# A graph network on one core: node-number scatters spread over five stages, edge counts moved forward, attention factors spread by 16-bit products of three exact parts, and weighing moved to ScalarE

## The diff under test

`number_nodes` holds the scatters of node numbers and is called in five places: 48 scatters behind the gathers of A1, 116 in M1, 64 in Y1, 48 behind the gathers of A2, and 116 in M2 (NT is 392). In the first layer the chain that makes the edge counts' reciprocals (a scan, its carry between rows, a reciprocal) moves from the end of A1 to a place before the wait for the gathers. Both factors are split into three 16-bit parts each (copy, subtract, copy, subtract, copy) and stored as such; in the sum stages they are spread by products of 16-bit operands whose 12 rows hold the three parts of the four heads, so the product adds the parts up again in 32 bits. The weighing of the messages goes from one VectorE instruction per block to 16 ScalarE instructions per block, each of 32 columns with its scale from a column of the weights. The diff is cut to these.

```diff
@@ -1087,6 +1087,17 @@
             flow(pe, B_THEN_A, (1, turn), (0, multiply))
+def number_nodes(pool, R, sem, tiles):
+    for t in range(*tiles):
+        pool.indirect_dma_start(out=R.node_dram, out_offset=bass.IndirectOffsetOnAxis(ap=R.place[:, t // 4, t % 4:t % 4 + 1], axis=0),
+                                in_=R.node[:, t // 4, t % 4:t % 4 + 1], in_offset=None,
+                                bounds_check=NPOS - 1, oob_is_err=False).then_inc(sem, 16)
+    pool.wait_ge(sem, 16 * (tiles[1] - tiles[0]))
 class Attention:
@@ -1098,7 +1109,7 @@
         self.msg, self.weights = sb("msg", [P, ET, RW]), sb("weights", [P, ET, HEADS])
-def attend_weights(nc, C, R, T, name, rows, w_in, factors, share_out):
@@ -1108,7 +1119,8 @@
     with Stage(nc, name) as st:
         kp = st.sb("kp", [ER, EL + 2], BF16)
         kf, kb, x, es, t1, mx, lin, loop, edge = (st.sb(n, [ER, EL]) for n in ("kf", "kb", "x", "es", "t1", "mx", "lin", "loop", "edge"))
-        factored, f_stored = st.sem("factored"), st.sem("f_stored")
+        parts = st.sb("parts", [ER, 6, EL], BF16)
+        factored, f_stored, numbered = st.sem("factored"), st.sem("f_stored"), st.sem("numbered")
         part = st.sb("part", [P, 8, HEADS, EC])
         parted = st.sem("parted")
         krow, lrow, crow, ccol = st.sb("krow", [1, ER]), st.sb("lrow", [1, ER]), st.sb("crow", [1, ER + 1]), st.sb("ccol", [ER, 1])
@@ -1124,7 +1136,6 @@
         loaded = [st.sem(f"loaded{i}") for i in range(DEEP)]
         block = st.block()
         tiles = -(-E // P)
-        n_scans = 5 if share_out is not None else 4
         @block.gpsimd
         def _(pool):
@@ -1133,6 +1144,7 @@
                 pool.indirect_dma_start(out=T.msg[:, t, :], out_offset=None, in_=rows,
                                         in_offset=bass.IndirectOffsetOnAxis(ap=R.src[:, t:t + 1], axis=0),
                                         bounds_check=NPOS - 1, oob_is_err=False).then_inc(gathered, 16)
+            number_nodes(pool, R, numbered, numbered_tiles)
         @block.sync
@@ -1146,14 +1158,16 @@
                 sp.dma_start(wide[at.slot(DEEP)][:, :], block_t(w_in, at + AB)).then_inc(loaded[at.slot(DEEP)], 16)
             flow(sp, [("B", BB)], (0, load))
-            sp.wait_ge(factored, 1)
-            for i, v in enumerate((edge, loop)):
-                sp.dma_start(factors[i, :, :].rearrange("h (c e) -> (h c) e", e=EL), v[:, :]).then_inc(f_stored, 16)
             if share_out is not None:
                 sp.wait_ge(share_ready, 1)
-                sp.dma_start(share_out[0, 0:SLOTS].rearrange("(c e) -> c e", e=EL), lin[0:EC, :]).then_inc(share_stored, 16)
+                sp.dma_start(share_out[0, 0:SLOTS].rearrange("(c e) -> c e", e=EL), edge[0:EC, :]).then_inc(share_stored, 16)
+            sp.wait_ge(factored, 1)
+            for i in range(2):
+                for k in range(3):
+                    sp.dma_start(factors[i, k, :, :].rearrange("h (c e) -> (h c) e", e=EL), parts[:, 3 * i + k, :]).then_inc(f_stored, 16)
+            if share_out is not None:
                 sp.wait_ge(share_stored, 16)
-            sp.wait_ge(f_stored, 32)
+            sp.wait_ge(f_stored, 96)
         @block.tensor
         def _(pe):
@@ -1176,18 +1190,20 @@
                 pe.matmul(col_ps[0:ER, 0:1], crow[0:1, shift:shift + ER], C.ones[0:1, 0:1], start=True, stop=True).then_inc(carried, 1)
             carry(0, kb, t1, 0, 1)
+            n = 1
+            if share_out is not None:
+                carry(1, kf, t1, EL - 1, 0)
+                n = 2
             pe.wait_ge(parted, 8)
             spread(l_ps, lambda j: chunks(part, j, 0), l_turned)
-            carry(1, t1, mx, EL - 1, 0)
-            carry(2, kb, t1, 0, 1)
+            carry(n, t1, mx, EL - 1, 0)
+            carry(n + 1, kb, t1, 0, 1)
             pe.wait_ge(w_ready, 1)
             pe.wait_ge(d_used, 1)
             for j in range(8):
                 ins = pe.transpose(d_ps[j // 4][:, j % 4 * P:j % 4 * P + ER], x[:, j * P:(j + 1) * P], C.ident[0:ER, 0:ER])
             ins.then_inc(w_turned, 1)
-            carry(3, kf, t1, EL - 1, 0)
-            if n_scans == 5:
-                carry(4, kf, t1, EL - 1, 0)
+            carry(n + 2, kf, t1, EL - 1, 0)
         @block.scalar
         def _(act):
@@ -1262,40 +1278,49 @@
             halves(lambda b, s: dve.tensor_tensor(es[:, s], es[:, s], s_ps[b][0:ER, :], ALU.add))
             leak(es)
+            n = 1
+            if share_out is not None:
+                link(dve.memset(mx[:, :], 1.0))
+                link(dve.tensor_tensor_scan(t1[:, :], keep, mx[:, :], 0.0, ALU.mult, ALU.add))
+                settle(1, kf, False, ALU.mult, ALU.add, 0.0, t1[:, :], t1)
+                link(dve.reciprocal(t1[:, :], t1[:, :]))
+                link(dve.scalar_tensor_tensor(out=edge[:, :], in0=nxt, scalar=0.0, in1=t1[:, :], op0=ALU.is_equal, op1=ALU.mult))
+                dve.sem_inc(share_ready, 1)
+                n = 2
             link(dve.tensor_scalar(lin[:, :], keep, BIG, -BIG, ALU.mult, ALU.add))
             dve.wait_ge(l_turned, 1)
             halves(lambda b, s: dve.tensor_tensor(x[:, s], x[:, s], l_ps[b][0:ER, :], ALU.add))
             leak(x)
             link(dve.tensor_tensor_scan(mx[:, :], lin[:, :], x[:, :], -BIG, ALU.add, ALU.max))
             link(dve.tensor_scalar(t1[:, :], kf[:, :], BIG, -BIG, ALU.mult, ALU.add))
-            settle(1, t1, False, ALU.add, ALU.max, -BIG, mx[:, :], mx)
+            settle(n, t1, False, ALU.add, ALU.max, -BIG, mx[:, :], mx)
             link(dve.tensor_tensor(loop[:, :], mx[:, :], es[:, :], ALU.max))
-            fill(2, lambda b, s: loop[:, s], mx[:, :])
+            fill(n + 1, lambda b, s: loop[:, s], mx[:, :])
             link(dve.tensor_tensor(x[:, :], x[:, :], mx[:, :], ALU.subtract))
             link(dve.tensor_tensor(es[:, :], es[:, :], loop[:, :], ALU.subtract))
             dve.sem_inc(subtracted, 2)
             dve.wait_ge(exped, 2)
             dve.sem_inc(w_ready, 1)
             link(dve.tensor_tensor_scan(t1[:, :], keep, x[:, :], 0.0, ALU.mult, ALU.add))
-            settle(3, kf, False, ALU.mult, ALU.add, 0.0, t1[:, :], t1)
+            settle(n + 2, kf, False, ALU.mult, ALU.add, 0.0, t1[:, :], t1)
             link(dve.tensor_tensor(t1[:, :], t1[:, :], es[:, :], ALU.add))
             link(dve.tensor_scalar(t1[:, :], t1[:, :], 0.5, None, ALU.max))
             link(dve.reciprocal(t1[:, :], t1[:, :]))
+            if share_out is not None:
+                dve.wait_ge(share_stored, 16)
             link(dve.scalar_tensor_tensor(out=edge[:, :], in0=nxt, scalar=0.0, in1=t1[:, :], op0=ALU.is_equal, op1=ALU.mult))
             link(dve.tensor_tensor(loop[:, :], edge[:, :], es[:, :], ALU.mult))
             link(dve.tensor_tensor(loop[:, :], loop[:, :], nxt, ALU.add))
+            for i, v in enumerate((edge, loop)):
+                for k in range(3):
+                    link(dve.tensor_copy(parts[:, 3 * i + k, :], v[:, :]))
+                    if k < 2:
+                        link(dve.tensor_tensor(v[:, :], v[:, :], parts[:, 3 * i + k, :], ALU.subtract))
             dve.sem_inc(factored, 1)
-            if n_scans == 5:
-                link(dve.memset(lin[:, :], 1.0))
-                link(dve.tensor_tensor_scan(t1[:, :], keep, lin[:, :], 0.0, ALU.mult, ALU.add))
-                settle(4, kf, False, ALU.mult, ALU.add, 0.0, t1[:, :], t1)
-                link(dve.reciprocal(t1[:, :], t1[:, :]))
-                link(dve.scalar_tensor_tensor(out=lin[:, :], in0=nxt, scalar=0.0, in1=t1[:, :], op0=ALU.is_equal, op1=ALU.mult))
-                dve.sem_inc(share_ready, 1)
-
-
-def attend_sum(nc, C, R, T, name, factors, w_in, out, which, part):
+def attend_sum(nc, C, R, T, name, factors, w_in, out, which, tiles):
@@ -1306,8 +1331,8 @@
         tmp = [st.sb(f"tmp{i}", [P, W]) for i in range(2)]
         res = [st.sb(f"res{i}", [P, W]) for i in range(DEEP)]
         wm = [st.sb(f"wm{i}", [P, 4, D]) for i in range(DEEP)]
-        fac = [st.sb(f"fac{i}", [HEADS, 2, W]) for i in range(DEEP)]
-        head = st.sb("head", [HEADS, D])
+        fac = [st.sb(f"fac{i}", [3 * HEADS, 2, W], BF16) for i in range(DEEP)]
+        head_f, head = st.sb("head_f", [3 * HEADS, D]), st.sb("head", [3 * HEADS, D], BF16)
         low = st.sb("low", [P, 1])
         mv, fin = st.sb("mv", [P, 2]), st.sb("fin", [P, 4])
         m_ps, a_ps, b_ps = ([st.bank(f"{n}{i}") for i in range(2)] for n in ("m", "a", "b"))
@@ -1323,18 +1348,13 @@
         @block.gpsimd
         def _(pool):
-            pool.memset(head[:, :], 0.0).then_inc(head0, 1)
-            pool.wait_ge(head0, 1)
-
-            pool.affine_select(out=head[:, :].rearrange("p (h f) -> p h f", h=HEADS), in_=head[:, :].rearrange("p (h f) -> p h f", h=HEADS),
-                               compare_op=ALU.not_equal, fill=1.0, base=0, pattern=[[-1, HEADS], [0, FH]],
-                               channel_multiplier=1).then_inc(head_set, 1)
```

(55 more changed lines are left out.)

## The computation

```python
src = concatenate([edge_index[0], loops]); dst = concatenate([edge_index[1], loops])
def _gat(x, src, dst, W, a_src, a_dst, b):           # H = 4 heads of 32 features
    xw = (x @ W).reshape(n, H, FH)
    al_s = einsum('nhf,hf->nh', xw, a_src); al_d = einsum('nhf,hf->nh', xw, a_dst)
    e = leaky_relu(al_s[src] + al_d[dst], 0.2)
    m = segment_max(e, dst); ee = exp(e - m[dst]); den = segment_sum(ee, dst)
    alpha = ee / den[dst]
    return segment_sum(alpha[:, :, None] * xw[src], dst).reshape(n, H * FH) + b
h = elu(_bn(_gat(x, src, dst, W1, ...), g1, beta1))
h = elu(_bn(_gat(h, src, dst, W2, ...), g2, beta2))
# later, in the convolution
cnt = segment_sum(ones, dst); inv_cnt = 1 / maximum(cnt, 1)
aggr = segment_sum(msg, dst) * inv_cnt
```

## Where the time went without the edit

| | before |
|---|---|
| median of 3 runs | 6876.05 us (6871.62 to 6881.04) |
| time of the profiled execution | 6873.26 us |
| its span | 6871.5 us |
| M1, weighted sum of layer 1 (3248 to 3525 us) | 277 us |
| Y1, projection between the layers (3525 to 3746 us) | 221 us |
| A2, weights of layer 2 (3746 to 4064 us) | 318 us |
| M2, weighted sum of layer 2 (4064 to 4340 us) | 276 us |
| mean busy share of the DMA engines, A2's gathers | 0.35 |
| TensorE's granted clock, M1 and M2 | 0.50 |
| TensorE's granted clock, Y1 | 0.96 |

### Profiler output for the unedited kernel

How to read it: one execution, slowest core, us unless ns; L and a number is a source line. 1 busy time by engine, 2 the same in 40 slices (tenths; PEclk the granted TensorE clock), 3 DMA queues, 4 the chain that set the end, 5 groups by cost and what they waited for, 6 DMA issues and landing times. The chain is left out here.

```text
span 6871.5 us, 87731 instructions
## 1 busy us (share of the span) xinstructions
PE 4877.9 (71%) x17676; PEld 2707.8 (39%) x17676; DVE 4032.1 (59%) x10592; ACT 2767.0 (40%) x5430; POOL 4421.9 (64%) x4556
## 2 busy tenths in 40 slices
PE   6102666999999987701977039467989967699996
PEld 1002444554454545500345013244546534344443
DVE  7200113777788877723878149685557767555554
ACT  0000113645546447700036000593247734466664
POOL 4776777775771754374731757576657678567777
PEclk6555556999999999955569555557999988899998
DMA  2002666655656559941879338698989967522221
GB/s 54 1 1 88 206 206 196 200 165 186 202 175 221 186 163 376 358 124 45 129 206 352 85 70 141 202 323 297 372 288 367 348 210 225 180 79 95 95 93 64
DMA packets 893602, 1266.47 MB, mean 184 GB/s; under 512 B 156362, under 2 KB 392683, under 8 KB 893224
## 3 DMA queue, kind: packets, MB, share of 16 engines
q1 hardware_dynamic: 779592, 1082.97, 48.7%
q0 software_dynamic: 113760, 180.91, 9.4%
HBM read 643.58 MB, written 621.04 MB: 184 GB/s over the span
## 5 line engine op out<-in xcount | busy, mean ns | idle before, releaser
L1133 POOL DMA_INDIRECT att_msg<-table_rw,place_src x392 | 400.0, 1021 | 364.8 <-DVE att_msg L1213 239.8
L608 DVE TENSOR_TENSOR T_xh<-T_p,lin_b 128x512 f32<-128x512 f32 x98 | 67.8, 692 | 828.3 <-PE T_p L590 828.3
L1334 POOL DMA_INDIRECT node_dram<-place_node,place x392 | 402.7, 1027 | 138.1 <-issue 138.1
L583 PE MATMUL T_t<-ident,T_xh 128*128 128x128 f32 x392 | 109.1, 434 | 515.4 <-DMA T_xh<-in_x 515.4
L619 POOL DMA_INDIRECT table_xh<-T_xh,place x392 | 381.4, 973 | 135.8 <-issue 110.4
L2118 POOL DMA_INDIRECT out_x<-F_out,place_node x392 | 392.2, 1001 | 111.5 <-issue 110.6
L1460 ACT ACTIVATE Y_elu_ex<-Y_x,place_bn 128x512 f32<-128x512 f32 x196 | 160.9, 821 | 636.2 <-DMA Y_x<-turned_b 320.2
L836 DVE SCALAR_TENSOR_TENSOR G_cand<-G_hn_,gate_b,G_r 128x512 f32<-128x512 f32 x294 | 220.7, 751 | 282.8 <-issue 186.7
L2137 PE MATMUL F_h<-F_x4T,ffn 128*128 128x512 f32 x784 | 373.8, 608 | 9.2 <-DMA F_x3T<-turned_d 9.2
L2175 ACT ACTIVATE F_hid<-F_h,ffn_b 128x512 f32<-128x512 f32 x392 | 269.5, 688 | 262.0 <-PE F_h L2137 260.2
L689 POOL DMA_INDIRECT G_msg<-table_rb,place_src x200 | 238.2, 1191 | 212.5 <-PE G_m L727 119.7
(11 more groups left out here) (362 smaller groups left out, 14610.8 us busy)
## 6 DMA issues: line engine op xcount, KB each, us to landing
turned_a<-G_out SPq DMA_DIRECT2D x196, 256.0 KB
table_ra<-G_rows_o SPq DMA_DIRECT2D x196, 256.0 KB
table_rw<-N_out SPq DMA_DIRECT2D x98, 264.0 KB
table_rw<-Y_out SPq DMA_DIRECT2D x98, 264.0 KB, 4.1
turned_c<-M_res SPq DMA_DIRECT2D x100, 256.0 KB
Y_x<-turned_c SPq DMA_DIRECT2D x100, 256.0 KB
C_part<-share SPq DMA_DIRECT2D x100, 256.0 KB
table_rb<-T_xh SPq DMA_DIRECT2D x98, 256.0 KB
```

The source lines that it names most:

```text
L1133: pool.indirect_dma_start(out=T.msg[:, t, :], out_offset=None, in_=rows, in_offset=bass.IndirectOffsetOnAxis(ap=R.src[:, t:t + 1], axis=0) ...
L1334: pool.indirect_dma_start(out=R.node_dram, out_offset=bass.IndirectOffsetOnAxis(ap=R.place[:, b, q:q + 1], axis=0), in_=R.node[:, b, q:q + ...
```

## Expected

GpSimd's scatters were taken to end the sum stages. Sum stages -114, projection +22, attention stages -2 and +11, making constants +2 gave -81 us, so 6795 us, with 6750 to 6850 us in 8 of 10 cases.

## Timing with the edit

Change in run time: -0.36%.

The changed kernel takes 6850.51 us (median of 5 runs, 6846.19 to 6860.08) against 6878.73 us before: a ratio of 0.9964 with a 95% interval of 0.9951 to 0.9976. It is 28 us faster, where 81 us had been forecast.

The account below looks back on a forecast made before the run.

Parts of the forecast that it names:

- the gain in the sum stages: In the two weighted-sum stages: from 277 us to 220 us each, so 57 us saved twice, 114 us.
- the cost of the scatters in their new places: Stages taking over scatters: projection +22 us, first attention stage -2 us, second +11 us, the last two including other changes.
- the split of the factors: Attention stages: ten split operations of at most 1.23 us each; in the second, split and scatters together add 11 us.
- The first half: Sum stages: GpSimd sets the end, 196 scatters at 1.38 us taking 270 of 277 us; 116 left take 160 us.
- ScalarE's small instructions: Weighing in the sum stages: 16 instructions of 32 columns per block, 0.26 us each, 4.1 us a block, 205 us a stage.
- its strongest way to a slower kernel: Sum stages: small scaled ScalarE instructions cost 0.35 us, stages take 285 us each, total about 6925 us; slower given 0.08.
- The projection: Between the layers, DMA engines 97% busy: 64 scatters at up to 0.56 us make 36 us, of which 22 are added.
- should overlap: Projection: part of the 36 us of DMA time for 64 scatters is hidden, so only 22 us are added.
- The tails of the weight stages: Ends of the attention stages: -2 us in the first, +11 us in the second, 48 scatters of about 1.3 us there.

## Afterwards

### Why the prediction was wrong

The forecast was 6795 us, 81 us less than before, in a range of 6750 to 6850 us. The measured time was 6850.5 us, 28 us less than the 6878.7 us of the kernel before beside it. The direction and the size of the gain in the sum stages were right, and the cost of the scatters in their new places was put far too low.

**The main cause of the outcome.** The two weighted-sum stages gained 111 us, and the stages that took over 160 of the 392 scatters gave 80 us back: 45 us in the projection between the layers, 13 and 22 us in the two stages that make the attention weights. Of the last, 11 us are the split of the factors, which was forecast; the rest is due to the scatters. With the projection's 64 scatters moved into the sum stages the kernel took 6814.2 us, 36 us less, and the projection 210.3 instead of 258.7 us. With half of the scatters behind the gathers moved there it took 6818.2 us, 32 us less, and each of the two weight stages was 12 us shorter. With all scatters back in the sum stages the projection took 213.2 us and the weight stages 331.5 and 330.1 us, and the whole kernel 6884.2 us, no better than before the change.

**The sum stages: right in size, partly by luck.** The forecast said that GpSimd's scatters (1.38 us each, 196 a stage) ended these stages, and that they would come down to 220 us, made up of 205 us of ScalarE, with VectorE's 190 us close behind, and 15 us for filling, draining and waits. They came to 222 and 230 us. The first half is borne out by the kernel with all scatters put back. In the second two errors cancel in the first layer: ScalarE was busy for 173 us only, VectorE for 193 us was the busiest, and it stood idle for 29 us, 8.8 of them waiting for loads. Its blocks started 3.88 us apart at best and 4.17 us on average. Each of the three parts of the change was needed, because each removes a limit of its own. With all scatters put back the sum stages took 276 and 278 us (GpSimd's limit), with 32-bit factors 252 us each (TensorE's, 4.75 us a block at a granted clock of 0.50, the lower of its two levels), with the weighing back on VectorE 240 and 247 us (VectorE's, 4.60 us a block). In total each of these three kernels was as slow as the one before the change or slower: 6884.2, 6898.0 and 6878.1 us. The three effects, 54, 30 and 18 us in the first layer, are not a sum: each is what one limit costs when the others are gone.

**ScalarE's small instructions: priced too high, without harm to the total.** The forecast took 0.26 us each from instructions of 128 columns with a scale and a bias, and feared 0.35 us as its strongest way to a slower kernel. At 0.35 us it reckoned 285 us a stage, though 16 x 50 x 0.35 us and its own 15 us for filling make 295. The trace shows a mean of 306 ns, and 319 of them one behind the other in 67.66 us, 0.212 us each, 3.4 us a block. ScalarE was busy for 173 of 222 us and never set the pace. The Trainium skill ("ScalarE: Activation LUTs", What ACT_TABLE_LOAD costs) gives 186 ns plus 0.833 ns a column, about 93 ns more for an operand taken by pointer, and 93 ns of overlap between neighbours: for 32 columns and a scale by pointer an estimate of 306 ns, 213 ns apart. The trace agrees within 1 ns.

**The projection: 22 us forecast, 45 measured, the largest miss in one stage.** The forecast saw that the DMA engines were full there and worked out at most 0.56 us of their time for a scatter, from the busy share of a sum stage. It then cut the 36 us that this makes to 22, since part "should overlap". Both steps failed. Nothing came off by overlap: without its scatters the stage is 48 us shorter, more than even the uncut 36 us. And 0.56 us was too low: 0.76 us a scatter were measured. That price came from a stage with idle DMA time, by way of a rate of bytes borrowed from another stage; whether this is what made it low was not tried. With 0, 64 and 128 scatters the stage took 210.3, 258.7 and 296.6 us, 0.67 us each over all. During the scatters the projection's DMA engines were 1.11 busy and moved 180 GB/s, against 1.03 and 370 without them, which makes 0.78 us a scatter. Of this the scatters' own packets are 0.07 us; the rest is that the packets of the large transfers took 173 ns each beside them instead of 82. A scatter writes 128 numbers of 4 bytes. The Trainium skill ("DMA: Bandwidth & Descriptors", Specifications) asks for at least 512 bytes in a transfer for the full rate, and says that smaller ones are read, changed and written back. That small writes are dear agrees with the stage times; no run here shows whether this is why the large transfers beside them slow down.

**The tails of the weight stages: 9 us forecast, 35 measured.** Here the forecast let two lengths run side by side, the softmax chain with its split (moved edge counts taken off, split added) and 48 scatters of 1.3 us, 62 us in all, and added nothing for the second. The first was about right: with half of the scatters gone these stages took 332.5 and 330.7 us, +1.3 and +11.0 on the kernel before, where -2 and +11 were forecast. The second was the step that failed: it took 78 us and not 62, and so set the end. The scatters ran from 3183.34 to 3253.92 us, 1.47 us each, where 1.29 us is the pace of those that nothing stretches (9 us in all), and the next stage began only 7.55 us behind the last of them. Every scatter from 3241.35 us on, with VectorE done, took 0.98 us; several before took 1.6 to 2.8, and three of them, as three in the second layer, ended 0.12 to 0.13 us behind a cast. The Trainium skill ("SBUF — State Buffer", SBUF: two separate sides) states that VectorE in a two-port mode, such as a copy of 32-bit values within SBUF, keeps GpSimd from writing its descriptors. The ends behind casts agree with it; it was not tried by itself here, and other long scatters lie beside operations that are not casts.

**What stays open.** Why the large transfers slow down beside the scatters was not found. The two better placements, none in the projection and half as many behind the gathers, were not run together. The stage behind the second sum, which has no scatters of this kind, took 351 to 353 us in all seven traces with the change or parts of it, and 347.9 us before; what these 3 to 5 us are was not found.

### What to carry to other kernels

Work moved off the engine that ends a stage is free only where the receiving stage has both the engine and the DMA time to spare: an idle GpSimd said nothing about the projection, whose DMA engines were full. Price small scattered writes there by what they take from the other transfers and not by their bytes (here 0.6 to 0.8 us of stage time for 128 numbers of 4 bytes, in which some 250 KB of large transfers would pass at 370 GB/s), and put them where the DMA share is lower and another engine sets the pace: with 84, 116, 140 and 148 scatters the first sum stage took 226, 222, 220 and 227 us, so up to there their number didn't show; with 196 it took 276 us. Where three engines have nearly the same work, expect a change to pay only when all three are relieved, and test each part by taking it back alone.

### What the runs showed of the hardware

- A scatter of 128 numbers of 4 bytes by GpSimd lengthened a stage whose DMA engines are full by 0.67 us on average (0.76 us for the first 64, 0.59 us for the next 64). While GpSimd issued one every 1.3 us, the rate fell from 370 to 180 GB/s: the scatters' own packets took 5.2% of the DMA engines' time, and those of the large transfers took 173 instead of 82 ns each.
- Beside casts of VectorE from 32 to 16 bits (100x1024, 0.69 us), six scatters took 1.63 to 1.68 us instead of 0.98 and ended 0.12 to 0.13 us behind the end of a cast. Others beside such casts were not longer.
- ScalarE instructions of 32 columns with a scale by pointer follow one another every 0.212 us.
- Behind the last scatter of a stage that does nothing else with GpSimd it took 7.55 and 6.46 us until the next stage began.
- With a contraction of 12 rows in 16 bits instead of 4 rows in 32 bits, the two products of a block took 0.59 and 0.63 us instead of about 2 us each (2.07 and 1.91), at the same granted clock of 0.50.
